# Causal attention: the mask of the transposed scores moves from TensorE matmuls to a GpSimd select on the probabilities

## What was changed

`mask_pair` is no longer called for the transposed scores. ScalarE takes the exponential of the unmasked block, and GpSimd then sets the entries that must not count to zero in `pT`, in a 128x2x128 block for each diagonal step, with an `affine_select`; `values` and later exponentials wait for it. `values` moves from the first to the second step of a pair, and `out_taken` one step later. GpSimd's own work is spread over the steps of a group, the sums of squares move to steps 3 and 4 (from 20 and 22), the splitting of the normalised rows to steps 16 to 18 (from 10 to 13), and the turns of the first halves of `q` and `k` for the next group to steps 20 to 23 (from 18 to 21). The output's turns and products move to other steps of the plan.

```diff
-                13: "p0", 14: "p1", 15: "p2", 16: "p3", 18: "q0a", 19: "q0d", 20: "k0a", 21: "k0d"}
-        PLAN = [{**BASE, 17: "t0", 22: "f0", 23: "t1"}, {**BASE, 7: "f1", 8: "t2", 9: "f2", 17: "t3", 22: "f3"},
+                13: "p0", 14: "p1", 15: "p2", 16: "p3", 20: "q0a", 21: "q0d", 22: "k0a", 23: "k0d"}
+        PLAN = [{**BASE, 17: "t0", 19: "f0"}, {**BASE, 7: "t1", 8: "f1", 9: "t2", 17: "f2", 18: "t3", 19: "f3"},
...
-        PARTS_AT, SQUARES_AT = 10, 20
+        PARTS_AT, SQUARES_AT = 16, 3
+
+        CUTS = [v for v in range(PR) if units[v // 2][1] >= units[v // 2][0] * CH]
...
+            def cut(n, v):
+
+                r, p = v // 2, v % 2
+                q0 = units[r][2]
+                wait_alone(pool, exp_ok, n * PR + v + 3, spare)
+                rows = pT[:, r % NP, 2 * p:2 * p + 2, q0:q0 + P]
+                pool.affine_select(rows, rows, [[0, 2], [1, P]], ALU.is_ge, zero, base=0,
+                                   channel_multiplier=-1).then_inc(cut_ok, 1)
...
             with pool.Fori(0, B) as b:
                 for g in range(GROUPS):
                     n = b * GROUPS + g
-                    if g == 0:
-                        finish_bias(b)
-                    norm(n + 1)
-                    if g == 2:
-                        finish_root(b)
-                        finish_scale(b)
-                    squares(n + 2)
-                    gain(n + 2)
+                    for v in range(PR):
+                        if v in CUTS:
+                            cut(n, v)
+                        if v == 3:
+                            gain(n + 1)
+                        if v == 7:
+                            norm(n + 1)
+                        if g == 0 and v == 5:
+                            finish_bias(b)
+                        if g == 2 and v == 15:
+                            finish_root(b)
+                        if g == 2 and v == 17:
+                            finish_mean(b)
+                        if g == 2 and v == 21:
+                            finish_scale(b)
+                        if v == 23:
+                            squares(n + 2)
...
-                diagonal = kt >= c * CH
                 for h in range(2):
                     a = STACK * h
                     mm = pe.matmul(ST[:, h, q0:BANK], kT[slot][a:a + STACK, p, kt * P:(kt + 1) * P],
-                                   qmT[a:a + STACK, p, c * BANK + q0:(c + 1) * BANK], start=True, stop=not diagonal)
-                if diagonal:
-                    mm = mask_pair(ST, 1, q0)
+                                   qmT[a:a + STACK, p, c * BANK + q0:(c + 1) * BANK], start=True, stop=True)
                 mm.then_inc(st_done, 1)
...
                 pe.wait_ge(exp_ok, n * PR + 2 * r + 4)
+                pe.wait_ge(cut_ok, n * len(CUTS) + 1 + sum(v < 2 * r + 2 for v in CUTS))
...
-                        if p == 0:
+                        if p == 1:
                             values(n, r - 1, (g - 1 - (r == 0)) % GROUPS)
...
                 if p == 0:
                     act.wait_ge(pv_done, n * R + r + 1)
+                    if v in CUTS:
+                        act.wait_ge(cut_ok, n * len(CUTS) + 1 + sum(u < v - 2 for u in CUTS))
...
-                        if v == 0:
+                        if v == 1:
                             out_taken(n, 1)
-                        if v == 2 * first_of[1]:
+                        if v == 2 * first_of[1] + 1:
                             out_taken(n, 0)
...
-                        if v in (PARTS_AT + 1, PARTS_AT + 3):
-                            parts_lo(n + 1, (g + 1) % 2, (v - PARTS_AT) // 2)
-                        if v in (SQUARES_AT, SQUARES_AT + 2):
-                            norm_squares(n + 2, (v - SQUARES_AT) // 2)
-                        if v == SQUARES_AT + 2:
-                            norm_variance(n + 2)
+                        if v in (PARTS_AT + 1, PARTS_AT + 2):
+                            parts_lo(n + 1, (g + 1) % 2, v - PARTS_AT - 1)
+                        if v in (SQUARES_AT, SQUARES_AT + 1):
+                            norm_squares(n + 1, v - SQUARES_AT)
+                        if v == SQUARES_AT + 1:
+                            norm_variance(n + 1)
```

More of the change, by code:

```diff
@@ L143, in causal_attention @@
         both_ok, mh_ok, ml_ok = sem("both_ok"), sem("mh_ok"), sem("ml_ok")
-        st_done, exp_ok, pv_done = sem("st_done"), sem("exp_ok"), sem("pv_done")
+        st_done, exp_ok, cut_ok, pv_done = sem("st_done"), sem("exp_ok"), sem("cut_ok"), sem("pv_done")
         ot_ok, inv_ok, o_ok = sem("ot_ok"), sem("inv_ok"), sem("o_ok")
@@ L277, in finish_root, with finish_mean, finish_scale @@
                 pool.tensor_tensor(rstd[:, 1, :], rstd[:, 0, :], half[:, 0:TILES], ALU.pow).then_inc(yr_ok, 1)
-            def finish_scale(b):
+            def finish_mean(b):
                 pool.tensor_tensor(xr[:, :, :], xr[:, :, :], mv[:, :, 0].unsqueeze(2).broadcast_to([P, TILES, E]),
                                    ALU.subtract).then_inc(ym_ok, 1)
+            def finish_scale(b):
                 pool.wait_ge(ym_ok, b + 1)
@@ L285, in finish_scale @@
                                    ALU.mult).then_inc(y_ok, 1)
+            zero = pool.to_reg(0.0)
+            def cut(n, v):
[5 more added lines that the diff above has]
+                                   channel_multiplier=-1).then_inc(cut_ok, 1)
+            pool.nop().then_inc(cut_ok, 1)
             squares(0)
@@ L290, in _ @@
             squares(1)
-            gain(1)
             with pool.Fori(0, B) as b:
@@ L294, in _ @@
                     n = b * GROUPS + g
-                    if g == 0:
-                        finish_bias(b)
-                    norm(n + 1)
-                    if g == 2:
-                        finish_root(b)
-                        finish_scale(b)
-                    squares(n + 2)
-                    gain(n + 2)
+                    for v in range(PR):
[15 more added lines that the diff above has]
+                            squares(n + 2)
             finish_bias(B)
+            for v in CUTS:
+                cut(B * GROUPS, v)
             finish_root(B)
@@ L453, in _ @@
                         if kind == "t":
-                            pe.wait_ge(o_ok, 2 * n + (2 if g == 0 else 1))
+                            pe.wait_ge(o_ok, 2 * n + (2 if i == 0 else i // 2))
                             finish_turn(i)
@@ L719, in _ @@
                 x_lo(0, m, Z[m])
[L720 to L730, removed]
+            for s in range(2):
+                norm_squares(0, s)
+            norm_variance(0)
+            for s in range(2):
+                parts_lo(0, 0, s)
+            take(0, qT, 0, Z[1])
+            take(1, kT[0], 0, Z[3])
             with dve.Fori(0, B) as b:
```

## The computation

```python
q = _layernorm(q, gq, bq)
k = _layernorm(k, gk, bk)
scores = jnp.einsum('nhld,nhmd->nhlm', q, k) * SM_SCALE
causal = jnp.tril(jnp.ones((L, L), dtype=bool))
scores = jnp.where(causal, scores, NEG)
attn = jax.nn.softmax(scores, axis=-1)
out = jnp.einsum('nhlm,nhmd->nhld', attn, v)
...
return out @ Wo.T + bo
```

## Where the time went without the edit

| what | value |
|---|---|
| median time | 5293.04 us |
| the profiled execution: its own time | 5298.64 us |
| the profiled execution: its span | 5297.0 us |
| TensorE busy, 100 to 1000 us of the span | 828.89 of 900 us, granted clock 0.97 |
| VectorE, ScalarE, GpSimd busy, same stretch | 580.77, 502.03, 386.81 us |
| GpSimd power (line 256), 31 of them between 100 and 1940 us | 10559 ns each |
| exponential of a full block (line 536, 128x1024) | 1024 ns each |

### One profiled run, no edit

One profiled execution on the slowest core, in us unless ns is written; L12 is line 12 of the kernel. 1 busy time (PEld: TensorE's weight loads), 2 busy tenths in 40 slices (PEclk: granted clock), 3 DMA queues, 4 the chain that ended last, 5 costly groups with the idle time before them and its releaser, 6 DMA issues.

```text
span 5297.0 us, 99651 instructions
## 1 busy us (share of the span) xinstructions
PE 4664.2 (88%) x35500; PEld 3680.8 (69%) x35500; DVE 3496.9 (66%) x6385; ACT 2724.7 (51%) x4775; POOL 2283.5 (43%) x1482
## 2 busy tenths in 40 slices
PE   5999999999999499999999989969999999989992
PEld 3555555555555288888888878858888888878881
DVE  4666666666666377777777745557777777765557
ACT  3555555555555265665556533335655655553330
POOL 5444435435344144444444434434444444444442
PEclk9999999999999699999999999989999999999996
DMA  1000000000000100000000011120000000001116
GB/s 62 25 2 25 25 2 25 25 2 26 21 6 17 57 18 17 17 18 17 19 17 17 16 43 49 49 64 18 18 19 17 17 17 17 17 26 40 49 49 220
DMA packets 153118, 160.38 MB, mean 30 GB/s; under 512 B 10267, under 2 KB 143414, under 8 KB 152758
## 3 DMA queue, kind: packets, MB, share of 16 engines
q1 hardware_dynamic: 147990, 139.45, 8.3%
q10 hardware_dynamic: 4896, 17.83, 1.0%
HBM read 102.42 MB, written 54.82 MB: 30 GB/s over the span
## 4 chain that ended last, share of the span: by engine, by line
PE 43%; DVE 11%; issue 8%; ACT 2%; DMA 1%; POOL 1%; DVEq 1%; SPq 0%; POOLq 0%
PE l_F L1198 12%; PE l_F L1325 5%; PE l_T L1325 5%; PE l_O L1252 4%; PE l_T L1237 3%; DVE l_mx L1568 3%; DVE l_mx L1571 3%; PE l_S L1336 2%; PE l_F L1216 2%; PE l_S L1227 2%; ACT l_prob L1390 1%; DVE l_ss L1536 1%; PE l_F L1336 1%; PE l_O L1336 1%; PE l_S L1229 1%
## 5 line engine op out<-in xcount | busy, mean ns | idle before, releaser
L659 DVE TENSOR_REDUCE a_pm<-a_S 128x2 f32<-128x1024 f32 (+3 forms) x768 | 729.6, 954 | 450.5 <-PE a_S L340 331.5
L536 ACT ACTIVATE a_pT<-a_ST 128x1024 f32<-128x1024 f32 (+3 forms) x792 | 642.1, 811 | 453.3 <-PE a_ST L340 344.4
L1116 POOL TENSOR_TENSOR l_ta<-l_kc,l_tab 128x512 f32<-128x512 f32 x130 | 168.0, 1293 | 1036.3 <-ACT l_kc L1371 1036.3
L1390 ACT ACTIVATE l_prob<-l_S,l_mx,l_rn 128x256 f32<-128x256 f32 x1024 | 493.8, 566 | 194.1 <-DVE l_mx L1571 194.1
L1237 PE MATMUL l_T<-l_ident,l_prob 128*128 128x128 f32 x2048 | 321.4, 293 | 197.2 <-ACT l_prob L1390 197.2
L1252 PE MATMUL l_O<-l_v,l_pT 128*128 128x65 f32 x4096 | 485.8, 272 | 0.0
L1252 PEld LDWEIGHTS l_O<-l_v,l_pT 128*128 128x128 f32 x4096 | 477.5, 192 | 0.0
L1152 POOL TENSOR_TENSOR m_hid_lo<-m_hid,m_hid_hi 128x512 fp32r<-128x512 f32 x192 | 248.9, 1297 | 494.7 <-ACT m_hid_hi L1462 493.5
L256 POOL TENSOR_TENSOR a_st<-a_st,a_half 128x64 f32<-128x64 f32 x33 | 348.5, 10559 | 215.0 <-DVE a_st L642 214.7
L1237 PEld LDWEIGHTS l_T<-l_ident,l_prob 128*128 128x128 f32 x2048 | 255.9, 151 | 242.2 <-ACT l_prob L1390 214.7
L365 PE MATMUL a_ST<-a_qmT,a_kT 64*128 64x512 f32 (+3 forms) x1584 | 335.6, 420 | 67.0 <-ACT a_pT L536 65.2
(11 more groups left out here) (237 smaller groups left out, 13131.1 us busy)
## 6 DMA issues: line engine op xcount, KB each, us to landing
m_x<-states SPq DMA_DIRECT2D x34, 512.0 KB, 4.0
l_xt<-states SPq DMA_DIRECT2D x130, 128.0 KB, 2.1
states<-l_yb SPq DMA_DIRECT2D x130, 128.0 KB, 1.7
states<-m_y SPq DMA_DIRECT2D x32, 512.0 KB, 3.0
a_xr<-x SPq DMA_DIRECT2D x9, 1024.0 KB, 6.2
a_xb<-x SPq DMA_DIRECT2D x9, 1024.0 KB, 8.2
states<-a_xr SPq DMA_DIRECT2D x9, 1024.0 KB, 4.4
f_y<-states ACTq DMA_DIRECT2D x18, 512.0 KB, 4.8
```

Source lines behind the costliest of these rows:

```text
L536: act.activation(pT[:, r % NP, 2 * p:2 * p + 2, q0:BANK], ST[:, :, q0:BANK], ACT.Exp).then_inc(exp_ok, 1)
L659: dve.tensor_reduce(pm[:, 2 * p:2 * p + 2, at:at + 1], S[v % 2][:, :, 0:k1 - k0], AX.X, ALU.max, negate=True).then_inc(max_ok, 1)
L1390: e = act.activation(prob[:, hh].rearrange("p a n -> p (a n)"), S[:, hh % HH, :], ACT.Exp, bias=mx[:, 1, hh:hh + 1], scale=rn[:, v, hh:hh ...
```

## Expected

The prediction took TensorE to bound the attention (busy 829 of 900 us). From 5293 us it took 116 for the mask, added 32 for the copy of k and 10 for waits: 5219, forecast as 5220 us, range 5165 to 5290.

## Timing with the edit

Run time stayed within half a per cent, down by 0.34%.

The changed kernel takes 5276.34 us, the median of 20 runs (5257.95 to 5298.86), beside 5292.95 us before. The ratio is 0.9966 with a 95% interval from 0.9952 to 0.9979, so 18 us are gained (11 to 25), a quarter of the 73 us that were forecast.

The account below looks back on a forecast made before the run.

Parts of the forecast that it names:

- the price of one set of four mask matmuls: TensorE in diagonal steps: each set takes 0.22 us on the path, so 528 sets removed save 116 us.
- The late copy of k at the group's end: Next group starts only behind the copy of k's last quarter: 1.0 us at 32 boundaries, 32 us lost.
- The selects: GpSimd: 0.6 us per select, 16 taking 10 us a group of about 50; few waits, some 10 us in all.
- The rival, a clock that falls at each boundary: Gaps at group starts halve TensorE's clock: 4 us more at 32 boundaries, 128 us, ending at 5345; chance of slower 0.11.

## Afterwards

### Why the prediction was wrong in size

The direction was right and the measured 5276 us lies inside the forecast range, but the forecast gain was 73 us and the measured one 18 (11 to 25). The main cause: **the mask matmuls that were taken off TensorE were worth 34 us, not 116.** With the mask alone left out of the kernel before, and no other change, it took 5261.5 us, a ratio of 0.9935 (0.9918 to 0.9951).

In what follows the loop is that over 32 groups of heads, and a group's 24 steps come in pairs of a first (even) and a second (odd) step. Sums over the loop are read from single traced executions.

- **The step that failed was the price of one set of four mask matmuls.** The prediction took 0.22 us, the time from the mask's start to the start of the next work, and multiplied it by 528 sets, as if nothing hid any of it. But without a mask the next work doesn't start where the mask did. In steps with 256 columns the mask started 0.22 us after the transposed scores, and values then another 0.22 later; without the mask, values start 0.30 us after the scores, so 0.14 is saved. Making the mask twice confirmed it from the other side: it cost 71 us for 528 more sets, 0.13 us each. 528 x 0.13 would be 69 us. The kernel before gave a hint: full blocks off the diagonal, with no mask, took some 0.41 us from the scores to values (steps 10 and 14), and diagonal blocks of the same width 0.45 (step 16) to 0.56 (step 0), so the two differ by 0.04 to 0.15, not by 0.22. It was a rough hint: leaving the mask out saved 0.12 and 0.14 us at these two steps.

- **Part of what was left was hidden behind a copy.** Bank X takes one turn in each step, and the next turn waits until ScalarE or VectorE has copied the last one out. In the old schedule the mask of the second step of a pair partly filled that wait: with the mask left out the way from the scores to the next work shrank by 0.14 us at step 4, but only by 0.04 at steps 3 and 5, and by nothing at step 21. Over the loop the first steps gave 35 us, which is 0.14 us for each of their 256 sets, and the second steps 17. With ScalarE's copies halved as well, the way shrank by another 0.09 at steps 3 and 5 and by 0.21 at step 21, so the copy was what held it there. (That run as a whole got slower than the one without the mask, while TensorE's granted clock fell from 0.97 to 0.93; as a time it proves nothing.) In the changed kernel the wait stands in the first steps of the pairs: with the mask put back there, step 4 kept its 0.48 us and step 6 fell from 0.68 to 0.55. That kernel took 5307.9 us, so in the new schedule, too, the mask was worth only some 26 us.

- **The late copy of k at the group's end was sized right, but it comes at 24 boundaries and not at 32.** The prediction gave it 1.0 us at each of 32 boundaries; the trace of the kernel after shows 0.97 us of waiting, and the wait's total, count and longest:

```profile
832.41 0.69 DVE L679 CAST a_kT<-a_X 128x512 fp32r<-128x512 f32 x1
833.34 0.33 PE L378 MATMUL a_S<-a_kT,a_qT 48*128 48x128 f32 x2 [0.97 <-DVE a_kT L679]
...
PE a_S L378 <- DVE a_kT L679: 23.2, 24, 1.0
```

  At the loop's turn between two sequences, where TensorE stood still for some 3 us before, it still does (2.7 to 3.4 us), and the copy adds nothing. The 23 us did not show as a loss, because the rest of the new schedule gave as much back, a term that the prediction had put at nothing. With neither mask nor select, the old schedule gained 34 us and the new one 30 (21 to 38): no difference that can be told, and the two traced loops are 1606.0 and 1606.9 us long. Between these two, steps 8 to 13 are 51 us shorter in sum in the new schedule, and steps 16 to 19 and those around the boundary (22 to 3) 47 us longer. The splitting of the normalised rows is part of it: when it left steps 10 to 13, the median time from the untransposed to the transposed scores fell from 1.27 to 0.34 us at step 12, but behind the splitting's new place it rose from 0.38 to 1.35 us at step 19. What gained the rest at steps 8 to 13 was not separated.

- **The selects cost what was allowed, but not as waits for them.** The prediction gave 0.6 us a select and 10 us of waits. They take 0.41 us, and leaving them out of the changed kernel brought it to 5267.3 us (ratio 0.9944 against 0.9966), some 12 us, with intervals that overlap a little. Values hardly wait for a select (0.6 us in all between 100 and 1700 us). The loss in the trace is one place in each sequence: with the selects in its order, GpSimd subtracts the row means at step 17 of the third group, just when VectorE splits k. That subtraction of VectorE's took 3.22 us instead of 0.68 and ended 0.55 us after GpSimd's 4.04 us did; TensorE waited 1.58 us for it, and 12.9 us in the 8 sequences:

```profile
PE a_X L358 <- DVE a_part_k L674: 12.9, 8, 1.8
```

  The Trainium skill's page "SBUF — State Buffer" (section "Who interferes with whom") says that a `tensor_tensor` of VectorE with both inputs in SBUF contends with GpSimd's reads, and by its section "SBUF: two separate sides" the loser blocks for the whole instruction; the 3.22 us agree.

- **The rival, a clock that falls at each boundary and costs 128 us, did not come here, but it was near.** Over 100 to 1700 us the granted clock is 0.96 before and 0.97 after, and behind all 24 waits of 0.97 us the work runs at full speed. In the changed kernel without selects and with values moved back to the first step of a pair, the same wait is 1.32 us, and behind 14 of the 24 the first step runs at the lower clock; that kernel took 5310 us, 43 more than with values in the second step. That it was the wait was not tested, so that the clock held in the changed kernel may be luck in part.

So of 116 us the mask gave 34; the schedule's moves about cancel; the selects took some 12; 18 are left. The parts sum within their intervals. What is not settled is the step from 69 us to 34. The copy explains some 17 of it: in the two traced executions the shorter ways add up to 52 us, and the executions differ by 51 (5298.6 and 5247.7 us). The rest goes with the clock: the other three executions without the mask took 5260 to 5267 us at a mean granted clock of 0.937 to 0.939, the traced one had 0.942, and the 19 of the kernel before had 0.939 to 0.943. At the same clock, 0.939 or 0.942, the few executions that there are differ by 45 to 49 us. Why most executions without the mask were granted less is open.

### What to carry to other kernels

Price work that is to leave an engine by comparing stretches with and without it (here diagonal blocks against full blocks off the diagonal), not by its own start-to-next-start: part of that distance belongs to whatever follows. Then ask, step by step, which other wait ends just behind it: a single shared bank, filled and emptied once per step, takes up what is saved wherever its copy is on the other side of that step. When long operations of GpSimd are moved, look at which operations of VectorE on SBUF they will now lie beside. And when a difference of some 10 us is to be explained, compare executions at the same granted clock: here those of one kernel lay up to 41 us apart with it.

### What the runs showed of the hardware that was not expected

- Four bf16 mask matmuls over 64 rows and 128 columns hold TensorE for 0.22 us before work over 128 rows, but 0.10 us before the transposed scores, which use 64 rows too; a second set of four adds 0.11. The rest of the 0.22 seems to be paid by whichever matmul stands last before the 128-row work: with no mask, scores of 256 columns take 0.30 us before values where they take 0.22 before a mask. Whether it comes from the change of rows or from the end of the accumulation was not tried.
- An `affine_select` of 128x256 f32 takes 413 ns on GpSimd, where a `tensor_tensor` of 128x512 takes 1273.
- A wait of 1.32 us at a group's start was followed by the lower clock in 14 of 24 groups (values of 512 columns then took 1.93 us instead of 1.07), and one of 0.97 to 1.02 us in none of 24, in two kernels without mask and selects that differ only in the step at which values and the output's copy stand.
- Shortening a copy made the kernel slower: with ScalarE's copies halved, TensorE's granted clock over 1600 us fell from 0.97 to 0.93, and the time rose by some 29 us though the waits themselves had shrunk. The columns left out stood at zero in that run, so the timing is not the only difference.
